# GpSimd's work put on ticks, with other places for gathers, combinations and projections of each chunk

### Which function is being tuned?

```python
# block 0, feed forward: 64 experts, 8 per token, hidden width 88
rw = route(x)                                   # weights of 8 of 64 experts for each token
expert_out = vmap(lambda gw, uw, dw: (silu(x @ gw.T) * (x @ uw.T)) @ dw.T)(Wg, Wu, Wd)
routed = einsum('eth,te->th', expert_out, rw)
x = x + gb * (routed + shared)
# block 1, attention: a recurrence over the first axis (16 steps) for 256 tokens and 16 heads
q, k = dpfp(h @ Wq), dpfp(h @ Wk)               # phi = x * roll(x), divided by its sum
v, beta = h @ Wv, sigmoid(h @ Wb)
def step(W, (k_i, v_i, q_i, b_i)):
    v_bar = einsum('bhvk,bhk->bhv', W, k_i)
    W = W + einsum('bhv,bhk->bhvk', b_i * (v_i - v_bar), k_i)
    y = einsum('bhvk,bhk->bhv', W, q_i)
# block 1, feed forward: 8 experts and a null expert, 2 per token, hidden width 512
```

### What does the change do?

GpSimd now goes through the same ticks as the other engines: its scatters of chunks 6 and 7, gathers, features, normalisations and second-layer scatters have ticks of their own (its instructions still wait for semaphores alone, so that the ticks set their order). The scatters of chunks 6 and 7 stand behind the first gathers. Gathers, combinations, the new x, the projection and the feature sums have tables of ticks for each chunk, where they stood at fixed distances from BEGIN before. BEGIN and STEP are other numbers (before: BEGIN of chunk 3 is 208, END 130, 162, 208, 240, 272, 296, 320, 344; BEGIN1 is 260 and 340, TICKS 375). Y_ON_PE goes from 5 to 3. In a tile pair the turning of the previous hidden tile stands ahead of the other work on TensorE, ScalarE copies it first, and the offsets of the next pair's weights are loaded one by one behind the matmuls.

```diff
--- before.py
+++ after.py
@@ -840,17 +840,40 @@
 SCORE_PARTS = 6
 
 
-BEGIN = (98, 130, 176, 208, 240, 272, 296, 320)
-Y_ON_PE = 5
-STEP = tuple(16 if m < Y_ON_PE else 12 for m in range(CHUNKS))
+Y_ON_PE = 3
+BEGIN = (97, 135, 179, 219, 243, 267, 291, 316)
+STEP = (19, 20, 20, 12, 12, 12, 12, 12)
 END = tuple(b + CB * n for b, n in zip(BEGIN, STEP))
+
+GATHER = ((60, 63, 74, 76),
+          (89, 90, 102, 106),
+          (144, 144, 154, 158),
+          (166, 167, 178, 179),
+          (191, 198, 209, 217),
+          (222, 222, 234, 241),
+          (245, 247, 255, 262),
+          (268, 271, 280, 284))
+COMBINE = ((74, 81, 82, 86),
+           (99, 103, 107, 111),
+           (153, 157, 161, 165),
+           (175, 185, 192, 192),
+           (210, 215, 215, 222),
+           (232, 240, 241, 243),
+           (256, 260, 264, 268),
+           (279, 283, 287, 291))
+X_NEW = (87, 116, 164, 194, 221, 245, 269, 292)
+PROJECT = (93, 122, 170, 204, 227, 251, 275, 298)
+FEATURES = (97, 127, 175, 209, 230, 256, 277, 305)
+
+SCATTER = ((98, 105, 112, 114), (114, 116, 124, 127))
+SCATTER1 = (155, 195, 237, 257, 298, 315, 336, 358)
+BEGIN1 = (271, 331)
+TICKS = max(END[7] + 20, BEGIN1[-1] + TILES1[len(BEGIN1) - 1] + 3, max(SCATTER1) + 1)
 
 HALVES = (0, 1)
 PIECES_DVE = tuple((op, z, half) for op in ("key", "old", "outer", "add", "query", "y") for z in range(LT) for half in HALVES)
 PIECES_PE = (tuple((op, z, half) for z in range(LT) for op in ("key", "old") for half in HALVES)
              + tuple((op, z, half) for z in range(LT) for op in ("outer", "add", "query") for half in HALVES))
-BEGIN1 = (END[3] + 20, max(END[6] + 20, END[3] + 20 + TILES1[0] + 2))
-TICKS = max(END[7] + 20, BEGIN1[1] + TILES1[1] + 3)
 
 
 def experts(nc, T, A, out):
@@ -1202,7 +1225,7 @@
                     mm = pe.transpose(ps[:, XT, i * P:(i + 1) * P], xt[:, q % XT_BUFS, i * P:(i + 1) * P], ident[:])
                 mm.then_inc(x_turned, 1)
 
-            def up0(p):
+            def up0(p, closes):
                 q = p // 2
                 pe.wait_ge(x_copied, q + 1)
                 if p >= 2:
@@ -1211,6 +1234,8 @@
                     t = 2 * p + i
                     mm = pe.matmul(ps[:, UP[p % 2], i * 256:i * 256 + 2 * HIDDEN], x_d[:, q % 2, t % 4 * P:(t % 4 + 1) * P],
                                    w_all[:, ds(offset[t], 2 * HIDDEN)], start=True, stop=True)
+                    if not closes:
+                        load_offset(t + 2)
                 mm.then_inc(up_done, 1)
 
             def turn_hidden(p):
@@ -1232,30 +1257,25 @@
                                    w_all[0:HIDDEN, ds(offset.pop(t) + 2 * HIDDEN, D)], start=True, stop=True)
                 mm.then_inc(down_done, 1)
 
-            def offsets(p):
-                for i in range(2):
-                    t = 2 * p + i
-                    offset[t] = pe.value_load(table0[0:1, t:t + 1], min_val=0, max_val=(EXPERTS - 1) * WSTEP)
+            def load_offset(t):
+                offset[t] = pe.value_load(table0[0:1, t:t + 1], min_val=0, max_val=(EXPERTS - 1) * WSTEP)
 
             def tiles0(p):
                 g, q = group_of_pair(p), p // 2
                 opens, closes = p == FIRST_PAIR[g], p == FIRST_PAIR[g + 1] - 1
                 if opens:
                     pe.wait_ge(table0_done, g + 1)
-                    offsets(p)
+                    load_offset(2 * p)
+                    load_offset(2 * p + 1)
                     turn0(q)
-                up0(p)
-                if not closes:
-                    offsets(p + 1)
+                up0(p, closes)
+                if not opens:
+                    turn_hidden(p - 1)
                 if p % 2 == 0:
                     if p + 2 < FIRST_PAIR[g + 1]:
                         turn0(q + 1)
-                    if not opens:
-                        turn_hidden(p - 1)
-                else:
-                    if p - 1 != FIRST_PAIR[g]:
-                        down0(q - 1)
-                    turn_hidden(p - 1)
+                elif p - 1 != FIRST_PAIR[g]:
+                    down0(q - 1)
                 if closes:
                     turn_hidden(p)
                     down0(q)
@@ -1288,15 +1308,16 @@
 
             def jobs(p):
                 for m, r, e in of_chunk(p):
-                    if r in (-27, -23, -19, -15):
-                        combine(m, (r + 27) // 4)
-                    if r == -13:
+                    for i in range(CT):
+                        if p == COMBINE[m][i]:
+                            combine(m, i)
+                    if p == X_NEW[m] + 1:
                         pe.wait_ge(x_new, m + 1)
                         ln_a.pe_x(pe, cols(x_fm, m))
-                    if r == -10:
+                    if p == X_NEW[m] + 4:
                         ln_a.pe_n(pe, m)
-                    if -8 <= r < -8 + CT:
-                        project(m, r + 8)
+                    if 0 <= p - PROJECT[m] < CT:
+                        project(m, p - PROJECT[m])
                     if m >= Y_ON_PE and r in Y_AT:
                         y_sums(m, Y_AT[r])
                     if e == 1 and m < Y_ON_PE:
@@ -1481,10 +1502,10 @@
                     copy0(q)
                 silu0(p)
                 if p % 2 == 0:
+                    if not opens:
+                        copy_hidden(q - 1)
                     if p + 2 < FIRST_PAIR[g + 1]:
                         copy0(q + 1)
-                    if not opens:
-                        copy_hidden(q - 1)
                 else:
                     if p - 1 != FIRST_PAIR[g]:
                         keep0(q - 1)
...
@@ -2016,43 +2038,44 @@
             tt = nc.gpsimd.tensor_tensor
             PIECES = 4
 
-            def scatter0(m):
+            def scatter0(m, part=range(CT)):
                 g = group_of(m)
-                pool.wait_ge(rows0_done, g + 1)
-                pool.wait_ge(h_kept, m + 1)
-                if m == GROUP0[g][0]:
-                    pool.wait_ge(T["blanked"], 16 * BLANKED[g])
-                for t in range(CT * m, CT * (m + 1)):
+                if 0 in part:
+                    pool.wait_ge(rows0_done, g + 1)
+                    pool.wait_ge(h_kept, m + 1)
+                    if m == GROUP0[g][0]:
+                        pool.wait_ge(T["blanked"], 16 * BLANKED[g])
+                for t in [CT * m + i for i in part]:
                     for k in range(TOP0):
                         pool.indirect_dma_start(sorted_x, bass.IndirectOffsetOnAxis(rows0[:, t, k:k + 1], 0),
                                                 h_tm[:, t * D:(t + 1) * D], None).then_inc(scattered0[g], 16)
 
-            def gather0(m, part=range(CT)):
-                g = group_of(m)
-                if m == GROUP0[g][0] and 0 in part:
-                    for i in range(2):
-                        pool.wait_ge(y_out[i], 16 * ((FIRST_PAIR[g + 1] // 2 + 1 - i) // 2))
-                if m == 0:
+            def gather0(m, i):
+                g, t = group_of(m), CT * m + i
+                if m == GROUP0[g][0] and i == 0:
+                    for n in range(2):
+                        pool.wait_ge(y_out[n], 16 * ((FIRST_PAIR[g + 1] // 2 + 1 - n) // 2))
+                if t == 0:
                     pool.wait_ge(gates_done, TOP0 * 3)
-                for t in [CT * m + i for i in part]:
-                    if t >= GATH:
-                        pool.wait_ge(combined, t - GATH + 1)
-                    for k in range(TOP0):
-                        pool.indirect_dma_start(gath[:, t % GATH, k * D:(k + 1) * D], None, sorted_y[g],
-                                                bass.IndirectOffsetOnAxis(rows_y[:, t, k:k + 1], 0)).then_inc(gathered0[t % GATH], 16)
-
-            def features(m):
-                if m == 0:
+                if t >= GATH:
+                    pool.wait_ge(combined, t - GATH + 1)
+                for k in range(TOP0):
+                    pool.indirect_dma_start(gath[:, t % GATH, k * D:(k + 1) * D], None, sorted_y[g],
+                                            bass.IndirectOffsetOnAxis(rows_y[:, t, k:k + 1], 0)).then_inc(gathered0[t % GATH], 16)
+
+            def features(m, t):
+                if m == 0 and t == 0:
                     pool.wait_ge(su_done, SHARED * CHUNKS)
                     pool.wait_ge(htm_done, CHUNKS)
-                for t in range(CT):
-                    step, z = CB * m + t // LT, t % LT
-                    o, r = phi[:, step % PHI_BUFS, z], raw[:, t % 2]
-                    if z == 0 and step >= PHI_BUFS:
-                        pool.wait_ge(query_prod, 4 * (step - PHI_BUFS + 1))
-                    pool.wait_ge(pr_kept, CT * m + t + 1)
-                    tt(o[:, :, :, 1:KD], r[:, :, :, 1:KD], r[:, :, :, 0:KD - 1], ALU.mult).then_inc(raw_used, 1)
-                    tt(o[:, :, :, 0], r[:, :, :, 0], r[:, :, :, KD - 1], ALU.mult).then_inc(raw_used, 1)
+                step, z = CB * m + t // LT, t % LT
```

(91 more changed lines are left out.)

### What did one profiled run look like?

One profiled execution on the slowest core, in us unless ns is written; L12 is line 12 of the kernel. 1 busy time (PEld: TensorE's weight loads), 2 busy tenths in 40 slices (PEclk: granted clock), 3 DMA queues, 4 the chain that ended last, 5 costly groups with the idle time before them and its releaser, 6 DMA issues.

```text
span 1946.4 us, 28655 instructions
## 1 busy us (share of the span) xinstructions
PE 1305.2 (67%) x8056; PEld 987.9 (51%) x8056; DVE 1104.4 (57%) x2589; ACT 852.2 (44%) x1812; POOL 833.8 (43%) x826
## 2 busy tenths in 40 slices
PE   2788888744677771677676777763218988644986
PEld 1455554432346561566565666652215767433764
DVE  3777777456445920023785455859594574893233
ACT  1466766622334341464553564552116554111643
POOL 2011111117777877633105625533873543373043
PEclk9999999957789886888887898875558999676988
DMA  7644454086134442333223323322111211011123
GB/s 300 191 146 146 142 152 143 26 324 224 62 118 148 134 147 90 105 95 98 82 82 98 113 84 110 105 67 98 40 48 47 66 35 39 2 45 35 46 72 95
DMA packets 226293, 204.40 MB, mean 105 GB/s; under 512 B 21372, under 2 KB 197269, under 8 KB 223093
## 3 DMA queue, kind: packets, MB, share of 16 engines
q1 hardware_dynamic: 197699, 150.31, 24.9%
q0 software_dynamic: 22528, 42.78, 7.3%
q10 hardware_dynamic: 5938, 9.69, 1.4%
HBM read 95.87 MB, written 106.82 MB: 104 GB/s over the span
## 4 chain that ended last, share of the span: by engine, by line
PE 22%; POOL 10%; issue 7%; ACT 6%; DVE 4%; DMA 1%; SPq 1%; POOLq 0%; DVEq 0%; ACTq 0%
PE psum L1358 4%; PE psum L1379 3%; POOL e_gath L2041 3%; PE psum L1269 3%; PE psum L1285 3%; POOL sorted_x L2074 2%; POOL w_all L2085 2%; ACT e_gath L1502 2%; PE psum L1231 2%; PE psum L1366 2%; PE psum L1212 2%; PE psum L1277 1%; POOL e_feat L2061 1%; PE psum L1202 1%; ACT e_ad L1467 1%
## 5 line engine op out<-in xcount | busy, mean ns | idle before, releaser
L2041 POOL DMA_INDIRECT e_gath<-sorted_y,e_rowsy x256 | 275.4, 1076 | 253.6 <-PE psum L1269 132.9
L2027 POOL DMA_INDIRECT sorted_x<-h_fm,e_rows x256 | 261.7, 1022 | 122.9 <-issue 77.7
L1748 DVE TENSOR_TENSOR e_a<-psum,e_g 128x176 f32<-128x176 f32 x224 | 75.4, 338 | 358.2 <-ACT e_g L1459 355.6
L1269 PE MATMUL psum<-ident,e_gath 128*128 128x128 f32 x512 | 103.2, 384 | 145.0 <-ACT e_gath L1502 145.0
L1212 PE MATMUL psum<-w_all,e_xd 128*128 x896 | 196.7, 348 | 2.3 <-ACT e_xd L1453 2.3
L298 DVE TENSOR_REDUCE at_negm<-psum 128x2 f32<-128x512 f32 x256 | 162.5, 683 | 60.7 <-PE psum L174 59.7
L1231 PE MATMUL psum<-w_all,e_ad 88*128 x896 | 138.9, 302 | 72.9 <-ACT e_ad L1467 65.4
L1269 PEld LDWEIGHTS psum<-ident,e_gath 128*128 128x128 f32 x512 | 95.6, 288 | 152.6 <-ACT e_gath L1502 152.6
L1231 PEld LDWEIGHTS psum<-w_all,e_ad 88*128 88x128 f32 x896 | 118.7, 206 | 100.0 <-issue 99.3
L1212 PEld LDWEIGHTS psum<-w_all,e_xd 128*128 128x128 f32 x896 | 158.1, 217 | 11.0 <-issue 4.9
L375 ACT ACTIVATE w_all<-psum 128x512 f32<-128x512 f32 x256 | 141.8, 591 | 19.5 <-PE psum L187 15.0
(11 more groups left out here) (299 smaller groups left out, 2873.2 us busy)
## 6 DMA issues: line engine op xcount, KB each, us to landing
sorted_y<-e_ys SPq DMA_DIRECT2D x134, 256.0 KB, 2.2
e_xt<-sorted_x SPq DMA_DIRECT2D x112, 256.0 KB
sorted_x<-zeros SPq DMA_DIRECT2D x10, 2048.0 KB
qk_parts<-at_part SPq DMA_DIRECT2D x96, 192.0 KB, 3.4
at_qs<-qk_parts SPq DMA_DIRECT2D x16, 576.0 KB
at_ks<-qk_parts SPq DMA_DIRECT2D x16, 576.0 KB
sorted_x<-zeros ACTq DMA_DIRECT2D x16, 512.0 KB
w_all<-in_w_all SPq DMA_DIRECT2D x1, 7296.0 KB, 24.3
```

The source lines that it names most:

```text
L1269: mm = pe.matmul(ps[:, ACC, i * P:(i + 1) * P], gath[:, t % GATH, k * D:(k + 1) * D], ident[:], start=(k == 0), stop=(k == TOP0 - 1))
L2027: pool.indirect_dma_start(sorted_x, bass.IndirectOffsetOnAxis(rows0[:, t, k:k + 1], 0), h_tm[:, t * D:(t + 1) * D], None).then_inc(scatter ...
L2041: pool.indirect_dma_start(gath[:, t % GATH, k * D:(k + 1) * D], None, sorted_y[g], bass.IndirectOffsetOnAxis(rows_y[:, t, k:k + 1], 0)).th ...
```

### What were the times without the change?

| | us |
|---|---|
| time, median of 2 runs | 1955.63 (1954.1 to 1957.16) |
| the profiled execution, its own time | 1948.97 |
| its span in the trace | 1946.4 |
| TensorE busy (mean granted clock 0.836 of full speed) | 1305.2 (67%) |
| VectorE busy | 1104.4 (57%) |
| ScalarE busy | 852.2 (44%) |
| GpSimd busy | 833.8 (43%) |

### Did it help?

Run time went down by 3.8%.

The changed kernel takes 1881.09 us (1881.02 to 1881.16, 2 runs) against 1955.63 us before: 74.5 us less, ratio 0.9619 with a 95% interval of 0.9577 to 0.966.

The account below looks back on a forecast made before the run. The prediction took the kernel as bound first by the expert tile pair loop on TensorE and ScalarE, held up once by GpSimd, then by VectorE's recurrence. 38 + 15 + 27 + 20 = 100 us off 1956 gives 1856 us, 8 in 10 between 1795 and 1925.

Parts of the forecast that it names:

- The forecast of about 38 us for moving the scatters: Before the first combination: 64 scatters, about 61 us, go behind the first gathers, which takes off about 38 us.
- one step of it: Scatters put behind the first gathers: the second group of tiles doesn't need them, and the third starts much later.
- The 15 us expected of the order within a tile pair: Whole pair loop: turning the hidden tile earlier gives ScalarE's copy more time before the down projection; 15 us.
- 27 from VectorE's holes: Recurrence after the pairs: gathers at own ticks fill part of 58 us of holes, two chunks' sums on TensorE; net 27 us.
- 20 from the second group of the second layer: Second layer, where TensorE waits 47.3 us for rows: second group starts 9 ticks earlier, its scatters wait less; 20 us.
- The feared outcome: GpSimd falls behind its ticks, two later chunks' combinations wait, only the first gain arrives: about 2002 us; slower by over 2% 0.08.

### Why was the prediction right, and where its sum was not?

The change made the kernel faster by 74.5 us (1955.63 to 1881.09), and the main cause, the largest that a run shows, is the one that was put first: GpSimd no longer issues 64 scatters ahead of the first gathers, so that the in-order engines no longer wait for these. TensorE's wait of 42.1 us ahead of the first combination shrank to at most 3.1 us, and 47.5 of the 76.8 us that the two traces differ by, counted from the first tile pair on, are won by pair 96 of 224, right behind that place. With the scatters alone put back in front, in the changed kernel, a wait of 36.2 us returned and the kernel took 1909.93 us, 26 us more by the ratios and 27.0 us in the traces. The other 16.6 us of this place remained with the scatters put back. They fit chunk 0's combination, which stands at ticks 74, 81, 82 and 86 instead of 71, 75, 79 and 83 and lets more tile pairs run first; this was not tried alone.

The forecast of about 38 us for moving the scatters lies between the 27 us that they are worth in the changed kernel and the 47.5 us of the whole place. It put the 64 scatters at 61 us, from busy time alone. In the trace before they hold GpSimd for 81.1 us, 1.27 us from one to the next; the first gather still came only 39.9 us sooner after the first pair, since it then waited 44.9 us for the tiles' results. And one step of it failed as a reason: that the moved scatters cost nothing, since the second tile group doesn't need them and the third starts much later. With the scatters alone moved in the old kernel, all ahead of the features of chunk 1, only 15.4 us arrived in the trace (ratio 0.9937, interval 0.9917 to 0.9956): ScalarE waited 24.4 us for those features. With the last 32 put behind the features, the load for pair 144 waited 28.0 us for them and held up a store behind it in the same queue, and 23.5 us arrived (ratio 0.984, interval 0.9786 to 0.9893). The changed kernel, whose ticks cut the scatters into eight pieces between other work, shows neither wait. So where the moved scatters stand is part of the gain.

The 15 us expected of the order within a tile pair were not borne out in the trace, where the pairs took 3.5 us longer with the old order put back; the timed runs put it at about 9 us, with intervals that overlap (0.9647 to 0.968 against 0.9577 to 0.966), and don't settle its size. The wait for ScalarE's copy did go, 34.9 us between 620 and 1000 us of the span, but 25.3 us of waits for VectorE stand in front of the hidden tile's turn instead of 8.7 us. A wait that is moved ahead of the other work loses the cover of that work.

Behind the pairs 47 us were forecast, 27 from VectorE's holes and 20 from the second group of the second layer. Measured were 21 us in all, all of them between the last pair and the second group's start (464.9 to 444.2 us). From that start to the end both kernels need the same time, 167.4 and 167.9 us, and the wait for that group's rows only fell from 40.5 to 34.0 us. This is the step that made the sum too large, 100 us instead of 75; 47.5 instead of 38 us at the first place hid part of it. Holes were filled as forecast: VectorE's idle time in that stretch fell by 32.7 us, and 12.0 us more of its work came into it. But the second group's 20 us did not come on top, since the two gains lie on one chain: the recurrence and routing of chunk 6, the scatters of its rows, then the group. The places of these rows were known 15.2 us sooner after the last pair, and only 5.6 us were won behind that. There GpSimd's list holds the group up in both kernels: the scatters stand behind 32 gathers of the first group's results and start 12.6 us after the places are known before the change and 7.8 us after it. Scatters ahead of these gathers were not tried; 7.8 us is an estimate, from this trace, of the most that the group's start could gain.

What fills the 21 us is only partly known. With the sums over y of chunks 3 and 4 back on VectorE the trace was 5.4 us longer, with chunks 4 to 7 prepared 8 ticks later 8.8 us, and neither showed in the timed runs. The new BEGIN and STEP were not tried alone, so the rest stays open, as do the 9 us won between pair 96 and the last pair.

The feared outcome, GpSimd behind its ticks so that later chunks wait, did not come in the changed kernel: from 620 to 1320 us TensorE waits at most 3.1 us ahead of a combination. A wait of that kind did come, 24.4 us of ScalarE for chunk 1's features, ahead of a projection and not of a combination, when the scatters alone were moved in one block.

### What carries over to other kernels?

An engine that only issues DMAs can hold up all others by the order of its list. Moving work out of the way of the first wait is half of it: look up who needs the moved work, and what shares a queue with the one who waits for it, and cut it into pieces that fit between these. Two gains on the same chain (a hole in the recurrence, an earlier start of what follows it) are to be counted once.

### What did the runs show of the hardware?

A load waiting in SyncE's queue held the stores behind it: no issue left the queue from 969.90 to 998.38 us, though the store behind needed nothing of the load. The last of the scatters that the load waited for is shown on GpSimd from 996.12 us for 0.97 us, so it ended there 1.3 us before the load left. The Trainium skill, page "Perfetto Trace Analysis", section "DMA Instruction — SWDGE (GPSIMD)", says that such an instruction's end in the profile is the end of writing descriptors and not of moving the data. The gap of 1.3 us agrees with it: the landing is not in GpSimd's rows and is read from who waits for it.

Indirect DMAs in a row held GpSimd longer than its busy time says: the 64 scatters ahead of the first gathers took 0.97 us each at the median, but started 1.27 us apart.

The same code ahead of the first tile pair took 553.0 to 562.9 us over the eight profiled executions. A difference below about 10 us between two kernels is therefore better read from the first pair on than from one whole span.
